# Logarithm and exponential for reciprocals, and re-timed loads and order, in a two-layer recurrent/attention and mixture-of-experts kernel

**Profiler page.** How to read it: one execution, slowest core, us unless ns; L and a number is a source line. 1 busy time by engine, 2 the same in 40 slices (tenths; PEclk the granted TensorE clock), 3 DMA queues, 4 the chain that set the end, 5 groups by cost and what they waited for, 6 DMA issues and landing times.

```text
span 3805.9 us, 46321 instructions; the slowest of 8 cores (3720.8 to 3805.9 us)
## 1 busy us (share of the span) xinstructions
PE 2746.9 (72%) x17466; PEld 1562.7 (41%) x17466; DVE 1201.8 (32%) x1367; ACT 1018.6 (27%) x1186; POOL 856.1 (22%) x1059
## 2 busy tenths in 40 slices
PE   2799979797889899971247995656656556566669
PEld 2567637575657676751113442222212122222123
DVE  4114303132221111115533235343454345434113
ACT  2111121111111111114512333344444444444201
POOL 1300305453445454532100011111111111111100
PEclk9899989899999999985578997777777777777669
DMA  9810682969986885129820597987776777777974
GB/s 194 246 39 23 132 215 69 170 111 164 173 155 102 170 160 101 46 64 314 229 32 28 99 174 133 170 137 131 127 126 112 127 132 121 120 119 120 169 181 155
DMA packets 212295, 512.85 MB, mean 135 GB/s; under 512 B 72896, under 2 KB 87008, under 8 KB 210544
## 3 DMA queue, kind: packets, MB, share of 16 engines
q0 software_dynamic: 149824, 352.93, 55.6%
q1 hardware_dynamic: 62256, 156.95, 12.3%
HBM read 1123.89 MB, written 94.91 MB: 320 GB/s over the span
## 4 chain that ended last, share of the span: by engine, by line
PE 56%; DMA 19%; DVE 12%; ACT 5%; issue 4%; DVEq 2%; SPq 1%; POOL 1%; another core or an unknown queue 0%; ACTq 0%; POOLq 0%
PE pG L615 10%; PE pU L615 10%; PE pY L630 9%; DMA w_e<-wpk,gidx 8%; DVE nrm L1770 5%; DMA ring<-w_in 4%; PE m_pgu L1635 4%; PE m_pa L1568 3%; PE m_pav L1611 2%; PE m_pe L1666 2%; DMA ring<-s_d 2%; PE m_pa L1589 2%; DVE rd L1789 2%; PE m_pav L1616 2%; PE d_pl L1320 2%
## 5 line engine op out<-in xcount | busy, mean ns | idle before, releaser
L817 POOL DMA_INDIRECT w_e<-wpk,gidx x552 | 555.2, 1006 | 676.2 <-PE pY L630 561.6
L1489 POOL DMA_DIRECT2D ring<-w_in x384 | 203.8, 534 | 1582.8 <-PE m_pgu L1635 916.5
L653 DVE TENSOR_TENSOR hb<-sl,pU 128x512 bf16<-128x512 bf16 x248 | 170.2, 686 | 1041.5 <-PE pU L615 893.7
L630 PE MATMUL pY<-w_e,hb 128*128 128x512 bf16 x1984 | 471.8, 380 | 12.3 <-issue 12.2
L615 PE MATMUL pG<-xT,w_e 128*128 128x256 bf16 x2944 | 379.7, 286 | 102.6 <-DMA w_e<-wpk,gidx 93.5
L645 ACT ACTIVATE sl<-pG 128x512 bf16<-128x512 f32 x248 | 148.1, 597 | 1121.3 <-PE pG L615 997.5
L615 PEld LDWEIGHTS pG<-xT,w_e 128*128 128x128 bf16 x2944 | 297.3, 102 | 189.9 <-issue 117.0
L1718 ACT ACTIVATE zoneB<-m_pa 128x1024 bf16<-128x1024 f32 (+1 forms) x320 | 277.3, 897 | 363.4 <-PE m_pa L1589 358.6
L615 PE MATMUL pU<-xT,w_e 128*128 128x256 bf16 x2944 | 362.8, 278 | 0.0
L615 PEld LDWEIGHTS pU<-xT,w_e 128*128 128x128 bf16 x2944 | 294.7, 100 | 40.6
L1635 PE MATMUL m_pgu<-ring,slots_fm 128*64 128x512 bf16 x1024 | 248.4, 434 | 51.2 <-DMA ring<-w_in 51.1
(11 more groups left out here) (236 smaller groups left out, 3073.2 us busy)
## 6 DMA issues: line engine op xcount, KB each, us to landing
ring<-w_in POOLq DMA_DIRECT2D x384, 512.0 KB, 12.6
ys_d<-yo SPq DMA_DIRECT2D x46, 512.0 KB
w_e<-wps POOLq DMA_DIRECT2D x24, 512.0 KB
xs_d<-zrow SPq DMA_DIRECT2D x1, 11776.0 KB, 39.1
xg<-xs_d SPq DMA_DIRECT2D x23, 512.0 KB
w_e<-wpk,gidx POOLq DMA_INDIRECT x552
xr<-x_in SPq DMA_DIRECT2D x16, 512.0 KB, 16.1
ysh_d<-yo SPq DMA_DIRECT2D x16, 512.0 KB
```

Source lines behind the costliest of these rows:

```text
L630: ins = tn.matmul(pY[tt][:, nn * 512:(nn + 1) * 512], hb[(u * 8 + c) % 3][:, k2 * TT + tt * 128: k2 * TT + tt * 128 + 128], w_e[:, w0 + k2 ...
L653: v.tensor_mul(hb[g % 3][:], sl[g % 2][:], pU[st % 2][:]).then_inc(s_hm, 1)
L817: g.indirect_dma_start(out=w_e[:, c * CKW + i * 2048:c * CKW + (i + 1) * 2048], out_offset=None, in_=wpk_in, in_offset=bass.IndirectOffset ...
L1489: g.dma_start(out=unit(i), in_=w1_in[q * 128:(q + 1) * 128, w * 2048:(w + 1) * 2048]).then_inc(s_wr[i % NRING], 16)
```

**Timings so far.**

| what | us |
| --- | --- |
| median of 3 runs | 3808.86 |
| the profiled execution's own time / its span on the slowest core | 3807.47 / 3805.9 |
| spans of the 8 cores | 3720.8 to 3805.9 |
| busy over the span: PE, DVE, ACT, POOL | 2746.9, 1201.8, 1018.6, 856.1 |
| PE idle before the routed gate matmuls (L615), released by `w_e` loads | 93.5 |
| PE idle before L1645 (T), L1611 (AV), L1589 (SC), L1666 (D) | 147.6, 130.7, 97.9, 83.2 |
| ScalarE table loads at L1727 and L1718, 59 each | 75.7 and 75.7 |
| layer 0 ends, combine, dispatch, slots, main stage starts (about) | 1691, 1932, 2057, 2116 |
| main stage's attention ends, block steps end (about) | 3530, 3660 |
| dispatch: 32 matmuls of one slot group / start to start of two groups | 8.5 / 17.1 |

**Computes.**

```python
# layer 0
xn = layernorm(x)
s  = rmsnorm(scan(lam, q, k, xn)) @ o_w.T                 # linear recurrence
g  = silu(shared_expert(xn) + sum of top-2 of 8 routed experts)   # 1024 -> 2048 -> 1024
x  = x + s * g
# layer 1
xn = layernorm(x)
q, k = l2norm(heads(Wq)), l2norm(heads(Wk))               # t / max(sqrt(sum t*t), 1e-8)
attn = softmax(causal(clip(q k^T * SCALE, -5, 5)) / 1.5)  # 16 heads of 64
s  = (attn @ v @ Wo.T + bo) * 0.5
y  = layernorm(xn);  se = layernorm(slot_embeds)
logits   = y @ se                                         # 16 experts x 64 slots
dispatch = softmax(logits over tokens);  combine = softmax(logits over slots)
slots    = dispatch^T @ y
eout     = (gelu(slots @ Wg) * (slots @ Wu)) @ Wd         # per expert, 1024 -> 2048 -> 1024
g  = silu(combine @ eout)
x  = x + s * g
```

**Patch.**

- Every reciprocal of a wide tile in the main stage (`nrm`, `rd`) becomes Ln and Exp on ScalarE, as steps of their own (SL, SM; FM); `nrm` is double, and VectorE frees the PSUM tile. Table loads of ScalarE are written out; gelu's is issued ahead of the wait, and the one back right after.
- `rr` is broadcast by a matmul with a diagonal, not through HBM. The dispatch transposes are taken one group later.
- Routed gate and up weights load when the up matmul is done, the down weights when the down product is; the scatter of layer 0 is paced by the shared expert's steps.
- 76 of the 384 weight units of the main stage are cast to bf16 copies in HBM in layer 0 (16 beside the scatter, 16 in the shared stage, 32 in the last 4 routed tiles) and at the start of the ring (12).
- Block steps are placed by counted time instead of a count of steps; gate and up alternate within GU. The output projection becomes steps (WO), ten of them between others, six after. The tail keeps the combine product; its loads are issued earlier.

```diff
+def pre_unit(k):
+    return 48 + k * 336 // NPRE          # NPRE = 76
...
-            r += [("QP", p, n), ("QP", p, n + 1), ("SS", p, n), ("SS", p, n + 1)]
+            r += [("QP", p, n), ("QP", p, n + 1), ("SS", p, n), ("SS", p, n + 1),
+                  ("SL", p, n), ("SL", p, n + 1), ("SM", p, n), ("SM", p, n + 1)]
...
-                if n % 9 == 0:
+                if n % 4 == 0:
                     base += nxt[:2]
...
+    for i in range(len(base) - 1, -1, -1):
+        if base[i][0] == "AV" and base[i][3] == 4 * base[i][2] + 3:
+            base.insert(min(i + 4, len(base)), ("FM",) + base[i][1:3])
+    put, todo, gap = [], [], 0
+    for ent in base:
+        put.append(ent)
+        gap += 1
+        if ent[0] == "FM" and ent[1] == 7:
+            todo += [("WO", 4 * ent[2] + t) for t in range(4)]
+            gap = 0
+        if todo and gap >= 3 and todo[0][1] < 10:
+            put.append(todo.pop(0))
+            gap = 0
+    base = put + todo
...
-            wait[0][0] -= 1
-            if wait[0][0] <= 0:
+            if now >= wait[0][0]:
...
-            wait = [[1, ("GC", q)], [2, ("T", q)], [1, ("TC", q)], [1, ("D", q)]]
+            wait = [[now, ("GC", q)], [now + 4.0, ("T", q)], [now, ("TC", q)],
+                    [now + 6.0, ("D", q)]]
...
+            def pre_cast(g, k):
+                q, w = pre_unit(k) // 6, pre_unit(k) % 6
+                g.dma_start(out=w1p_d[k * 128:(k + 1) * 128, :],
+                            in_=w1_in[q * 128:(q + 1) * 128, w * 2048:(w + 1) * 2048]
+                            ).then_inc(s_pre, 16)
...  (scatter)
+                            g.wait_ge(s_pd, 6 + (ab * NT + t) * 7 // 8)
                             g.indirect_dma_start(out=xs_d, ...)
+                            if t % 2 == 1:
+                                pre_cast(g, (ab * NT + t) // 2)
...  (rt_pool)
+                        def down(j, c):
+                            g.wait_ge(s_pd, 8 * (7 + j) + c + 1)
+                            part(j, c, 2, s_wd[c])
                         for j in range(NRT):
                             for c in range(NCK):
-                                g.wait_ge(s_pd, 8 * (7 + j) + c + 1)
-                                for i in range(3):
-                                    ... .then_inc(s_wl[c], 16)
+                                g.wait_ge(s_pu, st_gu(7 + j, c) + 1)
+                                part(j, c, 0, s_wl[c])
+                                part(j, c, 1, s_wl[c])
+                                if c > 0:
+                                    down(j, c - 1)
+                                if j >= NRT - 4:
+                                    pre_cast(g, 32 + (j - NRT + 4) * 8 + c)
+                            down(j, NCK - 1)
...  (c_sp, c_dve, c_pe, c_act)
-                sy.dma_start(out=rr_d.rearrange("(t p) -> p t", p=128), in_=rr_cols[:], ...)
-                sy.dma_start(out=rrB, in_=rr_d.partition_broadcast(128))
+                v.tensor_tensor(diag, ident_b broadcast, rr_cols broadcast, ALU.mult).then_inc(s_rr, 1)
+                for n in range(4):
+                    ins = tn.matmul(prr[:, n * 512:(n + 1) * 512], one_f,
+                                    diag[:, n * 512:(n + 1) * 512], start=True, stop=True)
+                for hf in range(2):
+                    s.copy(rrB[:, hf * 1024:(hf + 1) * 1024],
+                           prr[:, hf * 1024:(hf + 1) * 1024]).then_inc(s_rb, 1)
...  (d_pe)
-                    if j >= 1:
-                        tr(j - 1)
+                    if j >= 2:
+                        tr(j - 2)
+                tr(NCH - 2)
...  (m_pool)
+                    if i == NRING:
+                        for k in range(64, NPRE):
+                            pre_cast(g, k)
+                    if i in ahead:
+                        g.wait_ge(s_pre, pre0 + 16 * NPRE)
+                        src = w1p_d[ahead[i] * 128:(ahead[i] + 1) * 128, :]
...  (m_act)
-                        s.activation(nrm[:], buf(ent)[:], ACT.Sqrt).then_inc(rl(ent), 1)
+                    elif kind == "SL":
+                        s.wait_ge(s_nc, p * 4 + n + 1)
+                        s.activation(nrm[n % 2], nrm[n % 2], ACT.Ln)
+                        s.drain()
+                        s.activation(nrm[n % 2], nrm[n % 2], ACT.Exp, scale=-0.5).then_inc(s_nl, 1)
+                    elif kind == "AV" and ent[3] == 4 * ent[2] + 3:
+                        s.activation(rd[:], pAV[:, 512:1024], ACT.Ln).then_inc(s_fl, 1)
+                    elif kind == "FM":
+                        s.activation(rd[:], rd[:], ACT.Exp, scale=-1.0).then_inc(s_fe, 1)
                     elif kind == "GC":
+                        tables.use(s, "gelu_and_others")
                         s.wait_ge(s_wf, ...)
                         s.activation(gate_sb[q % 2][64:128, :], pGU[0:64, :], ACT.Gelu).then_inc(s_gl, 1)
+                        tables.use(s, "natural_log_exp_and_others")
...  (m_dve)
-                        v.tensor_scalar(nrm[:], nrm[:], 1e-8, None, ALU.max)
-                        v.reciprocal(nrm[:], nrm[:])
+                        v.tensor_scalar(nrm[n % 2], buf(ent)[:], 1e-16, None, ALU.max).then_inc(rl(ent), 1)
...
-                        v.reciprocal(rd[:], pAV[:, 512:1024])
-                        v.tensor_mul(attnout[:, c0:c0 + 512], pAV[:, 0:512], rd[:]).then_inc(s_fn, 1)
+                        v.tensor_copy(av_sb[:], pAV[:, 0:512]).then_inc(s_fc, 1)
+                    elif kind == "FM":
+                        v.tensor_mul(attnout[:, c0:c0 + 512], av_sb[:], rd[:]).then_inc(s_fn, 1)
+                    elif kind == "WO":
+                        v.tensor_scalar(wt[t], buf(ent)[:], 0.5, None, ALU.mult).then_inc(rl(ent), 1)
...  (tail)
-                    (18 matmuls per tile into pW, and eout_d, wo_b loaded at the start of the tail)
                     (16 matmuls per tile into pC)
```

More of the change, by code:

```diff
@@ L36, with __init__, use @@
 WBIG = 65536.0
+NPRE = 76
 NRING = 8
+class Tables:
+    def __init__(self):
+        self.now = None
+    def use(self, s, name):
+        if self.now != name:
+            s.preload_act_table_set(name)
+            self.now = name
+def pre_unit(k):
+    return 48 + k * 336 // NPRE
 def main_order():
@@ L258, in build_core_program @@
             s_wl = [sem(f"s_wl{c}") for c in range(NCK)]
+            s_wd = [sem(f"s_wd{c}") for c in range(NCK)]
             s_xg = [sem(f"s_xg{i}") for i in range(2)]
@@ L779, in sh_pool @@
                         for c in range(NCH):
+                            if c == 1:
+                                for k in range(16, 32):
+                                    g.wait_ge(s_pd, 17 + k)
+                                    pre_cast(g, k)
                             if c > 0:
@@ L1080, in build_core_program @@
         s_cl = [sem(f"s_cl{i}") for i in range(3)]
-        s_cx = [sem(f"s_cx{i}") for i in range(4)]
+        s_cx, cx0 = s_xin[0:4], 48
         s_cg = [sem(f"s_cg{i}") for i in range(3)]
@@ L1169, in c_pool @@
                 g.dma_start(out=bv_row, in_=bv_in).then_inc(s_k1, 16)
+                g.dma_start(out=bo_d, in_=bo_in).then_inc(s_k1, 16)
                 for t in range(NT):
@@ L1228, in c_dve @@
                 yo_all(v)
+                v.memset(one_f, 1.0)
                 def first(t):
@@ L1422, in build_core_program, with eo_b, ct_load @@
         for ent in order:
-            if ent[0] in ("TL", "TT", "VP", "QP", "SS", "SC"):
+            if ent[0] in ("TL", "TT", "VP", "QP", "SS", "SC", "WO"):
                 item[ent] = len(item)
+        s_tl = sem("s_tl")
+        s_te = sem("s_te")
+        s_tb = sem("s_tb")
+        wo_b = fmbuf[:, 0:8192]
+        bo_row = sqb[0][0:1, :]
+        wt = [zoneB[:, 0:2048], zoneB[:, 2048:4096], zoneB[:, 8192:10240],
+              zoneB[:, 10240:12288]]
+        wt += [fmbuf[:, 8192 + i * 2048:10240 + i * 2048] for i in range(4)]
+        wt = [w.bitcast(F32) for w in wt] + [nrm0[:], bse_bc[:]]
+        wt += [vbuf[:, i * 2048:(i + 1) * 2048].bitcast(F32) for i in range(6)]
+        def eo_b(c):
+            z, o = (vbuf, 12288 + c * 1024) if c < 4 else (zoneB, c * 1024)
+            return z[:, o:o + 1024]
+        last = {item[ent] % 2: ent for ent in order if ent in item}
+        ct = eb[0:3]
+        ld0 = [32 * ((NT - q + 2) // 3) for q in range(3)]
+        def ct_load(sy, t):
+            sy.dma_start(out=ct[t % 3], in_=comb_d[t * 128:(t + 1) * 128, :]
+                         ).then_inc(s_cl[t % 3], 16)
         s_ry = [sem(f"s_ry{i}") for i in range(2)]
@@ L1428, in build_core_program @@
         s_ce = sem("s_ce")
-        s_co = [sem(f"s_co{i}") for i in range(2)]
+        s_co, co0 = s_so, 16 * 8
         s_wv = sem("s_wv")
@@ L1484, in m_pool @@
                     g.wait_ge(s_x1[b], 16 * 4)
+                ahead = {pre_unit(k): k for k in range(NPRE)}
                 for i in range(6 * 64):
+                    if i == NRING:
+                        for k in range(64, NPRE):
```

(58 more changed lines are left out.)

233 lines of the change are left out of this document (142 added, 91 removed).

**After the run.** Faster: a run takes 13.7% less time than it did.

The changed kernel takes 3287.5 us (median of 3) against 3808.9 us before: ratio 0.8628, 95% interval 0.859 to 0.8665.

What follows compares the result with a forecast made beforehand. The prediction took the order of steps, with VectorE's reciprocals in line, to bind the main stage, and the weight stream next; 3809 less 305, 37, 35, 30 and 60 gave about 3,340 us, range 3,220 to 3,500.

Steps and rivals of the forecast that it cites:

- The main cause: the reciprocals on VectorE: Main stage: VectorE's reciprocals, 317 us in all, stand in line before what frees `m_pa`, `m_pav` and the block steps.
- The sum: Whole kernel: 3809 - 305 - 37 - 35 - 30 - 60 is about 3,340 us.
- the main stage's term: Main stage: 1,240 us instead of 1,545, with other traffic and stalls counted, so 305 us off.
- the next limit is the weight stream: Main stage: 308 units at 3.2 us and 76 cast ahead at 1.7 us make about 1,110 us.
- 300 of 459 us of waits go: Main stage: of PE's 459 us idle before T, AV, SC and D, some 300 us were expected to go.
- earlier routed loads, 30 us: Routed loads issued earlier were to take some 30 us off the 93.5 us of waits.
- `rr` through a matmul: Ahead of the main stage: the trip of `rr` through HBM, 46 us, becomes about 9, so 37 us off.
- The dispatch groups: Dispatch stage: groups go from 17.1 to about 11 us, with a longer end, so 35 us off.
- The tail: Tail, 146 us: loses projection and load, then held by 1.25 MB of traffic per tile: about 85, 60 off.
- The rival on the slower side: Main stage keeps its length, casts slow routed loads by some 100 us: near 3,830 us; chances 0.03 within 2%, 0.01 slower.

**Why the prediction was right, term by term.**

**The main cause: the reciprocals on VectorE.** The forecast was that VectorE's reciprocals (6.55 us for a `nrm` tile, 3.36 for an `rd` tile, 64 in all) stand in line before what PE waits for. With each of them replaced by a 0.69 us pass in the kernel before, and nothing else changed, the time fell by 247 us (ratio 0.9351, interval 0.9299 to 0.9403). With the reciprocals put back into the changed kernel it took 3463.7 us instead of 3287.5, 176 more. The 247 us are nearly half of the 521 that the whole change took off, and most of the 325 that the main stage lost.

**The sum.** It came to 467 us off and 521 were measured, well inside the range. The terms that were short are the main stage (305 forecast, 325 measured), the dispatch stage (35 and 51) and the tail (60 and 79). That the main stage's term came so close is in part luck, since the step that gave it failed (below).

**The rest of the main stage.** "Stage" is here the main stage from its first matmul to its last T, 1536.5 us before and 1212.7 after. With the reciprocals out of the kernel before it is 1290 us, 78 more than in the changed kernel, though the changed kernel's stage also holds the output projection, 63 us of PE's time. Reading all weights as fp32 in the changed kernel, without the casts ahead, costs 54 us of stage; doing gate and then up, without the alternation, costs 41. Together that is 95; if the projection costs what it keeps PE busy, there are 78 + 63 = 141 to explain, and up to 46 are not separated. Three parts of the new order, undone, moved nothing that can be told from noise: block steps placed by counted time (3291.8 to 3297.7 us without it), and spread norm steps with gelu's table loaded early (3284.9 to 3302.2 us without them).

**A step that failed: "the next limit is the weight stream".** The sum took the new main stage from the stream: 1,110 us by its rate and 1,240 with stalls, close to the 1,218 measured. But with 336 of 384 units read as plain bf16, which brings the DMA share from 0.92 to 0.51, the stage was only 16 us shorter. The stream was a lower bound of about the right size and not the cause, so the closeness of this term was luck. What holds the stage now is not shown. PE is busy 0.75 of the time, and its largest group of waits is before SC, for ScalarE's exponentials (106 us), behind which Ln and Exp now stand; but with placing by count that group fell to 34 us and the time stayed. The rate itself was right: without casts the DMA share was 1.03 and the stage 1266 us for 64 blocks, 19.8 us a block, where 19 had been reckoned.

**A step that was too simple: "300 of 459 us of waits go".** PE's idle time before T, AV, SC and D went from 459 to 239 us, 220 less; before SC it rose, from 97.9 to 122.8. The stage gained more than that: GU's weight matmuls fell from 248.4 to 136.3 us of PE's time (their alternation had not been priced), and the granted clock rose from 0.75 to 0.83 in the middle of the stage.

**A term credited in the main to the wrong change: earlier routed loads, 30 us.** Loading gate and up weights one product sooner was to save 30 us of PE's waits for `w_e`. Over the eight cores these were 91.2 us in the mean before and 93.2 after; without the casts, which go through the same queue, they were 87.8. Two more traces with the old loads (the cheap passes, and gate and up alternating in the kernel before) show 104 and 99, so the earlier loads brought 3 to 16 us, not 30. On core 6 the routed stage took 1132 us before and 1135 after, from its first gate matmul to the issue of its last store. Layer 0's 24 us came mostly from ahead of that: before, 32 scatters of the routed tokens went out in a row, and of the 50 us in which they did PE was busy 23.9; paced, 49.7. The windows from 150 to 200 us on core 6, before and after (length, busy time of PE, of its weight loads, of VectorE, ScalarE and GpSimd, granted clock, DMA share, GB/s):

```profile
150.00:200.00 50.00, 23.89 (x119) 11.89 (x117) 2.06 (x3) 1.79 (x3) 31.95 (x33) 0.63 0.48 180
```

```profile
150.00:200.00 50.00, 49.74 (x383) 37.84 (x387) 7.41 (x10) 6.98 (x11) 20.70 (x24) 1.00 0.93 177
```

Core 6 reaches the routed stage 24 us earlier, cores 4, 5 and 7 earlier by 28, 38 and 33; cores 0 to 3 do not, since the same scatters had not held them up (cores 0 and 1, before: PE busy 150 of 150 us from 100 to 250). The pattern is the same in the other traces: with the scatters in a row cores 4 to 7 reach the routed stage at 556 to 573 us, with them paced at 519 to 539. No run paced the scatters alone, and why only these cores were held up stays open.

**Terms of the right kind, sized low.** `rr` through a matmul gave 39 us with the combine stage, as reckoned (37). The dispatch groups went from 17.1 to 8.2 us, not 11: PE's waits for VectorE between groups fell from 48.0 to 6.5 us, and the granted clock of the stage is 0.93 after and 0.79 before. The tail lost 79 us, not 60: it was thought to be held by its 1.25 MB of traffic per tile, and was not; PE is busy 57 of its 68 us, and its waits for the loads add up to some 3 us.

**The rival on the slower side** had it that 24 us a block was all the DMA gives, and that the casts would slow the routed loads by some 100 us. Without casts the stream took 19.8 us a block; and the casts cost PE 42 us more of waits for `w_e` on core 0, 17 on core 1, and 5 in the mean over the cores.

**What stays open.** With the reciprocals put back, the changed kernel's stage is still 157 us shorter than that of the kernel before, with the output projection in it. Alternation is worth 29 to 41 us where it was measured and the casts 54, neither of them beside reciprocals on VectorE in the new order. How much of the rest comes from VectorE freeing the projections' tile, the second norm tile or the later product was not separated. Fewer table loads of ScalarE are not a candidate: the main stage had 142 of them before and has 129 after, 182 and 166 us.

**What to carry to other kernels.**

Look for the slow instruction in an engine that takes its steps in the order of the list, and price it by what stands behind it: 64 reciprocals, 317 us of an engine busy a third of the time, gave 247 us when cheap passes stood in their place. To learn what a step costs, replace it by a cheap pass in the old kernel. With the reciprocals gone, re-timing the steps moved PE's waits from one line to another (75 us more before T, 72 fewer before SC) and gained nothing, so the wait before one line isn't a price. And a limit worked out to about the measured length isn't yet the cause: lighten it and see. Look at every core, too: a cost that one core doesn't show (the casts, on core 3) stood on another (42 us on core 0).

**What the runs showed of the hardware that was not expected.**

- On cores 4 to 7 of the kernel before (core 6 in these numbers), and not on cores 0 and 1, while 32 indirect scatters went out at 1.3 us each, PE's matmuls came singly, mostly 0.7 to 3.1 us apart, with no wait that the profile shows, and its granted clock fell to its lower level (0.50 in 175 to 200 us). The same scatters paced over the shared expert left it at 1.00. That the scatters are the cause is read from the times alone.
- Matmuls that go to two 64-column halves of the array overlap more when they alternate: 1024 of them kept PE busy for 136.3 us, against 198.8 with gate then up in the same kernel, at 407 ns each. The Trainium skill, page "TensorEngine Tiling (Array Packing)", section "Key Properties", says that tiles operate independently and can execute in parallel; the trace agrees.
- Ln and Exp cost the same, 1.05 and 1.06 us for 128x1024 fp32, with no table load between them. The Trainium skill, page "ScalarE: Activation LUTs", says that the time per element is the same for every function (section "Step-by-step: what each stage is for") and names a set that holds both (section "Table sets: the hidden batching unit"); the trace agrees.
- At nearly the same rate (171 and 181 GB/s by the profile's count, which has a 128x2048 unit as 512 KB either way), the stream cast from fp32 showed a DMA share of 1.03 and the bf16 copies 0.51.
